# Four engines' loops written out in a ten-stage transformer kernel

## The chip, the cores and the metric

The kernel runs on one core of a Trainium2 chip. The metric is the device time of one execution in microseconds (us), the median of three runs.

## The reference, cut to what matters

Two layers follow one another on 2048 tokens of width 256. Each is a sandwich: half of a feed-forward network (FFN), an attention, half of the same FFN again, each behind a layer norm and added to the running `x`. The layer-0 FFN squares a ReLU, the layer-1 FFN uses GELU with biases; the order of the two FFNs in the middle follows from the lines.

```python
x = x + 0.5 * _L0_ffn_ref(_layernorm(x), w_fc, w_proj)      # 640 hidden, relu squared
x = x + _L0_attn_ref(_layernorm(x), w_qkv, w_proj)          # 16 heads of 16, 2 x 1024 tokens
x = x + 0.5 * _L0_ffn_ref(_layernorm(x), w_fc, w_proj)
x = x + 0.5 * _L1_ffn_ref(_layernorm(x), w1, b1, w2, b2)    # 1024 hidden, exact gelu
x = x + _L1_attn_ref(_layernorm(x), wq, wk, wv, wo)         # 32 query heads, 8 key heads
x = x + 0.5 * _L1_ffn_ref(_layernorm(x), w1, b1, w2, b2)
```

## The kernel before

All of `x` stays in SBUF, and every engine runs its own instruction stream through ten phases; semaphores order the streams. An FFN takes the tokens in 4 groups of 512: TensorE makes hidden tiles of 128x512 in PSUM, ScalarE applies the nonlinearity and makes a half-precision copy, VectorE makes the rest of the split, and TensorE multiplies both parts back into the model width. The first attention (`mix`) takes 8 steps (`half`), each of them one pair of token tiles: TensorE scores, ScalarE exponentials, TensorE values, while VectorE finds the maxima for the next step and TensorE turns queries, keys and values for the next two. Steps 0 to 5 run in a loop of three rounds of two steps, whose index is held in a register; steps 6 and 7 are written out, and prepare one and no following step. The FFN phases loop over groups (`Fori`), with the last group, on VectorE the last two, written out; the first FFN is written out on VectorE, ScalarE and GpSimd but loops on TensorE. The layer-1 attention is written out in full.

Of the kernel before, what the change touches and what calls it, by code (L numbers as in the profile page):

```python
# [31 lines left out]
GROUPS = NT // GT  # L32
# [15 lines left out]
MIXES = NT // 2  # L48
# [91 lines left out]
def before(j, used):  # L140


    steps = [n for n, b in enumerate(used * 2) if b == used[j] and n < j + len(used)]
    return j + len(used) - steps[-1]
# [77 lines left out]
def macaron_kernel(nc, x, apart, fc0, down0, fc1, down1, b1, b2, qkv0, wo0, qkv1, wo1, out):  # L222
    phases = plan()

    with ExitStack() as ctx:
# [9 lines left out]
        def view(t, at, *dims):  # L235

            return bass.AP(t, at, [[t.shape[1], P], *[list(d) for d in dims]])
# [226 lines left out]
        def _(pe):  # L464
# [9 lines left out]
            def ffn(k):  # L474
                W, V, nb, hid = up[k.layer], down[k.layer], k.nb, HID[k.layer]

                def hidden(g, j):

                    b = k.banks[j]

                    pe.wait_ge(s["t_ready"], k["t_ready"] + g * nb + j - before(j, k.banks) + 1)
                    for c in range(DC):
                        if j == 0:
                            pe.wait_ge(s["xl_ready"], k["xl_ready"] + g * DC + c + 1)
                        for n, part in enumerate((XH, XL)):
                            mm = pe.matmul(C[:, b * BANK:(b + 1) * BANK],  # L486
                                           W[:, c * hid + j * P:c * hid + (j + 1) * P],
                                           part[:, c * GTOK:(c + 1) * GTOK],
                                           start=(c == 0 and n == 0), stop=(c == DC - 1 and n == 1))
                    mm.then_inc(s["h_ready"], 1)  # L490

                def to_model(g, j):

                    if j == 0:
                        pe.wait_ge(s["resid"], k["resid"] + g)
                    pe.wait_ge(s["ul_ready"], k["ul_ready"] + g * nb + j + 1)
                    for t in range(GT):
                        for n, part in enumerate((UH[k.rings[j]], UL[k.rings[j]])):

                            mm = pe.matmul(B[:, t * D:(t + 1) * D], part[:, t * P:(t + 1) * P],  # L500
                                           V[:, j * D:(j + 1) * D],
                                           start=(j == 0 and n == 0 and t % 2 == 0),
                                           stop=(j == nb - 1 and n == 1), skip_group_check=True)
                    mm.then_inc(s["down_done"], 1)

                def group(g, last):
                    for j in range(nb):

                        if j + 2 < nb:
                            hidden(g, j + 2)  # L510
                        elif not last:
                            hidden(g + 1, j + 2 - nb)
                        if j + 3 == nb and not last:
                            transposes(k, g + 1)
                        elif j + 3 == nb and k.next:
                            transposes(k.next, 0)
                        to_model(g, j)

                if not k.primed:
                    transposes(k, 0)  # L520
                if k is not phases[0]:
                    pe.wait_ge(s["resid"], k["resid"] - 1)
                hidden(0, 0)
                hidden(0, 1)
                if k is phases[0]:
                    pe.wait_ge(up_down_ready, 2)
                with pe.Fori(0, GROUPS - 1) as g:
                    group(g, False)
                group(GROUPS - 1, True)

# [261 lines left out]
            def mix(k):  # L792
# [177 lines left out]
                    if c in (1, 3, 5, 6):  # L970
                        {1: turn_v, 3: blocks_v, 5: turn_q, 6: turn_k}[c](c // 5)
                turn_m(0)
                with pe.Fori(0, MIXES // 2 - 1) as r:
                    w = pe.snap(r * 2)
                    half(w, 0, 2)
                    half(w + 1, 1, 2)
                half(MIXES - 2, 0, 1)
# [56 lines left out]
        def _(act):  # L1034
# [8 lines left out]
            def ffn(k):  # L1043
                def group(g, last):
                    for j in range(k.nb):
                        n, b, t = g * k.nb + j, k.banks[j], k.rings[j]
                        act.wait_ge(s["h_ready"], k["h_ready"] + n + 1)

                        act.wait_ge(s["down_done"], k["down_done"] + n - before(j, k.rings) + 1)
                        src = C[:, b * BANK:(b + 1) * BANK]  # L1050
                        if k.layer == 0:
                            nc.scalar.activation(T[t], src, ACT.Relu, scale=RSCALE).then_inc(s["t_ready"], 1)
                            act.wait_ge(s["t_ready"], k["t_ready"] + n + 1)
                            nc.scalar.activation(U[t], T[t], ACT.Square).then_inc(s["u_done"], 1)
                            act.wait_ge(s["u_done"], k["u_done"] + n + 1)
                        else:
                            nc.scalar.activation(T[t], src, ACT.Gelu, bias=b1s[:, j:j + 1]).then_inc(s["t_ready"], 1)  # L1057
                            act.wait_ge(s["t_ready"], k["t_ready"] + n + 1)
                        nc.scalar.activation(UH[t], (U if k.layer == 0 else T)[t], ACT.Copy).then_inc(s["uh_ready"], 1)  # L1059
                        if j + 2 == k.nb and not last:  # L1060
                            split_high(k, g + 1)
                        elif j + 2 == k.nb and k.next:
                            split_high(k.next, 0)

                nc.scalar.preload_act_table(ACT.Exp if k.layer == 0 else ACT.Gelu)
                if not k.primed:
                    split_high(k, 0)
                if k is phases[0]:
                    for g in range(GROUPS - 1):
                        group(g, False)  # L1070
                        if g == 1:
                            weights_high(0)
                else:
                    with act.Fori(0, GROUPS - 1) as g:
                        group(g, False)
                group(GROUPS - 1, True)

# [86 lines left out]
            def mix(k):  # L1164
# [83 lines left out]
                blocks_v(0, 0)  # L1248
                turned_q(1, 1)
                turned_k(1, 1)  # L1250
                with act.Fori(0, MIXES // 2 - 1) as r:
                    w = act.snap(r * 2)
                    half(w, 0, 2)
                    half(w + 1, 1, 2)
                half(MIXES - 2, 0, 1)
# [42 lines left out]
        def _(dve):  # L1298
# [63 lines left out]
            def ffn(k):  # L1362
                def group(g, left):
                    ffn_group(k, g, left)

                dve.wait_ge(s["resid"], k["resid"])
                first_group(k)
                statistics(k, 1)
                with dve.Fori(0, GROUPS - 2) as g:
                    group(g, 2)  # L1370
                group(GROUPS - 2, 1)
                group(GROUPS - 1, 0)
# [109 lines left out]
            def mix(k):  # L1482
# [107 lines left out]
                    if c == 6:  # L1590
                        turned_k(1, 1)
                turned_m(0, 0)
                with dve.Fori(0, MIXES // 2 - 1) as r:
                    w = dve.snap(r * 2)
                    half(w, 0, 2)
                    half(w + 1, 1, 2)
                half(MIXES - 2, 0, 1)
# [118 lines left out]
        def _(pool):  # L1716
# [7 lines left out]
            def ffn(k):  # L1724
                def group(g, last):
                    if k.layer == 1:
                        pool.wait_ge(s["xn_ready"], k["xn_ready"] + g + 1)
                        xs = view(X, g * (GT * D), (D, GT), (1, D))
                        nc.gpsimd.tensor_tensor(xs, xs, view(b2h, 0, (0, GT), (1, D)), ALU.add)\
                            .then_inc(s["bias_added"], 1)  # L1730
                    if not last:
                        rsqrt(k, g + 1)
                    elif k.next:
                        rsqrt(k.next, 0)

                if not k.primed:
                    rsqrt(k, 0)
                if k.layer == 0:

                    for g in range(GROUPS - 1):  # L1740
                        rsqrt(k, g + 1)
                        if k is phases[0] and g == 0:
                            zero(KT, k_zeroed)
                            for t in MT:
                                nc.gpsimd.memset(t[:, :], 0.0).then_inc(k_zeroed, 1)
                            pool.wait_ge(k_zeroed, 4)
                        if k is not phases[0]:
                            pads_1(g)
                    rsqrt(k.next, 0)
                    return  # L1750
                with pool.Fori(0, GROUPS - 1) as g:
                    group(g, False)
                group(GROUPS - 1, True)

# [210 lines left out]
```

## Time and profile before

| what | value |
| --- | --- |
| time, median of 3 runs | 961.89 us (961.15 to 966.49) |
| the profiled execution | 964.93 us, span 963.2 us |
| busy, share of the span: TensorE, VectorE, ScalarE, GpSimd | 85%, 75%, 67%, 14% |
| chain that ended last: TensorE, VectorE, ScalarE, issue | 54%, 26%, 11%, 5% |
| instructions recorded | 24479 |
| instruction queues, two together | 89 packets, 1.26 MB |
| granted TensorE clock, 200 to 300 us / 300 to 400 us / 450 to 510 us | 0.98 / 1.00 / 0.76 |
| longest "issue" piece seen ahead of the first attention, at 119.18 us | 1.64 us |

The chain of waits is followed back from the last instruction; each of its pieces has a start, a length in us and the engine, tile and line that held up the end. "issue" is time in which an engine waited for nothing that the profile shows. The span is the traced part of one execution.

### The profile page before, as it was taken

The page shows a single profiled execution, that of the slowest core. Times are in us where ns is not written, and L with a number is a line of the kernel's source. Part 1 is how long each engine was busy: PE and PEld are TensorE (multiplying, and loading weights), DVE is VectorE, ACT ScalarE, POOL GpSimd, SP SyncE. Part 2 cuts the span into 40 slices and gives each one's busy share as a digit, 9 for nine tenths or more (in the row PEclk, how much of TensorE's full clock was granted, in tenths as well). Part 3 has the DMA queues.
Part 4 walks back from the last instruction along what each step waited for, and adds up shares of the span by engine and source line. Part 5 has one row for each costly group of instructions (what it writes and reads, how often), then busy time and mean ns, then how long its engine had stood idle before and what let it go on. Part 6 is the DMA issues. An engine that isn't in the chain of part 4 may idle for free.

```text
span 963.2 us, 24479 instructions
## 1 busy us (share of the span) xinstructions
PE 822.2 (85%) x9856; PEld 490.3 (51%) x9856; DVE 720.0 (75%) x1128; ACT 640.8 (67%) x1220; POOL 130.8 (14%) x208
## 2 busy tenths in 40 slices
PE   4888779898988888986889988988889888898897
PEld 2555466666655555642444444444444444456554
DVE  6768666666687777668898888888888888614764
ACT  7974445465547866652477778777877877764665
POOL 2204410000055232010000000000000000002320
PEclk9999889999999999997599999999999999989999
DMA  6000000000200000002000000000000000000001
GB/s 219 1 1 1 1 2 2 0 0 0 88 1 3 0 1 0 1 14 53 2 19 20 19 19 19 19 19 18 17 17 15 20 10 3 2 2 1 23 22 44
DMA packets 16009, 17.28 MB, mean 18 GB/s; under 512 B 5360, under 2 KB 12016, under 8 KB 15920
## 3 DMA queue, kind: packets, MB, share of 16 engines
q1 hardware_dynamic: 15920, 16.01, 5.9%
q8 instruction: 65, 1.06, 0.5%
q14 instruction: 24, 0.20, 0.1%
HBM read 7.35 MB, written 2.10 MB: 10 GB/s over the span
## 4 chain that ended last, share of the span: by engine, by line
PE 54%; DVE 26%; ACT 11%; issue 5%; POOL 1%; DMA 1%; SPq 1%; DVEq 0%; ACTq 0%; POOLq 0%
PE C L729 13%; DVE NMP L1439 9%; PE C L713 7%; PE B L500 6%; PE C L486 4%; ACT work L1155 4%; PE A L806 4%; PE C L564 3%; DVE work L1347 3%; DVE bn L1302 3%; DVE X L1336 2%; PE C L878 2%; ACT KT L1155 2%; PE C L858 2%; DVE KT L1485 2%
## 5 line engine op out<-in xcount | busy, mean ns | idle before, releaser
L1155 ACT ACTIVATE work<-C 128x512 f32<-128x512 f32 (+1 forms) x428 | 209.8, 561 | 82.7 <-PE C L713 82.7
L1439 DVE TENSOR_REDUCE NMP<-A 128x2 f32<-128x1024 f32 (+4 forms) x160 | 177.8, 1111 | 24.0 <-PE A L595 23.3
L1439 DVE TENSOR_REDUCE NMP<-B 128x2 f32<-128x1024 f32 (+4 forms) x160 | 177.8, 1111 | 23.5 <-PE B L595 23.5
L713 PE MATMUL C<-KA 32*128 32x128 f16 (+3 forms) x1152 | 164.1, 277 | 17.6 <-ACT work L1155 10.9
L713 PEld LDWEIGHTS C<-KA 32*128 32x128 f16 x1152 | 70.4, 93 | 128.2 <-ACT work L1155 79.0
L1155 ACT ACTIVATE KT<-C 128x512 f32<-128x512 f32 (+1 forms) x212 | 105.4, 558 | 31.4 <-PE C L713 31.3
L486 PE MATMUL C<-work,up_w 128*128 128x512 f16 x416 | 110.6, 388 | 6.5 <-DVE up_w L1706 4.7
L729 PE MATMUL C<-work,VG 128*32 128x128 f32 (+3 forms) x1536 | 108.1, 395 | 8.5 <-ACT OT L1142 6.5
L500 PE MATMUL B<-down_w,work 128*128 128x256 f16 x640 | 84.1, 275 | 27.0 <-DVE work L1347 26.2
L500 PEld LDWEIGHTS B<-down_w,work 128*128 128x128 f16 x640 | 60.1, 98 | 59.3 <-DVE work L1347 35.4
L1347 DVE TENSOR_TENSOR work<-work 128x512 f16<-128x512 f32 x80 | 63.2, 806 | 33.2 <-ACT work L1059 33.2
L595 PE MATMUL A<-KA 32*128 32x128 f16 (+3 forms) x576 | 65.0, 284 | 7.7 <-DVE NMP L1439 6.6
L595 PE MATMUL B<-KA 32*128 32x128 f16 (+3 forms) x576 | 64.3, 283 | 7.6 <-DVE NMP L1439 6.8
L1799 POOL CAST AH<-ON 128x256 f16<-128x256 f32 x16 | 6.6, 412 | 414.0 <-DVE ON L1460 414.0
L486 PEld LDWEIGHTS C<-work,up_w 128*128 128x128 f16 x416 | 39.4, 100 | 43.3 <-DVE work L1323 11.0
L1199 ACT ACTIVATE work<-C 128x512 f32<-128x512 f32 x64 | 37.5, 598 | 31.7 <-PE C L863 30.8
L729 PEld LDWEIGHTS C<-work,VG 128*32 128x32 f32 x1536 | 37.6, 110 | 38.1 <-issue 23.3
L729 PE MATMUL C<-KT,VG 128*32 128x128 f32 (+3 forms) x768 | 53.7, 396 | 3.7 <-ACT OT L1142 3.0
L1057 ACT ACTIVATE work<-C,b1s 128x512 f32<-128x512 f32 x48 | 33.0, 687 | 35.2 <-PE C L486 24.5
L1059 ACT ACTIVATE work<-work 128x512 f16<-128x512 f32 x80 | 50.4, 630 | 2.5
L1514 DVE TENSOR_REDUCE NM<-B 128x4 f32<-128x512 f32 x64 | 42.6, 686 | 11.0 <-PE B L841 10.7
L1313 DVE SCALAR_TENSOR_TENSOR work<-X,mv,rstd 128x256 f32<-128x256 f32 x96 | 43.3, 513 | 6.0 <-POOL rstd L1722 6.0
(223 smaller groups left out, 1423.5 us busy)
## 6 DMA issues: line engine op xcount, KB each, us to landing
KA<-QA SPq DMA_DIRECT2D x48, 64.0 KB
KA<-QA SPq DMA_DIRECT2D x96, 32.0 KB
X<-x SPq DMA_DIRECT2D x4, 512.0 KB, 8.4
out<-X SPq DMA_DIRECT2D x4, 512.0 KB, 3.0
QA<-fc SPq DMA_DIRECT2D x1, 1024.0 KB, 5.0
QA<-down SPq DMA_DIRECT2D x1, 1024.0 KB, 7.5
KA<-NMT SPq DMA_DIRECT2D x64, 2.0 KB
VS<-qkv SPq DMA_DIRECT2D x1, 768.0 KB, 8.8
```

The source lines that it names most:

```text
L486: mm = pe.matmul(C[:, b * BANK:(b + 1) * BANK], W[:, c * hid + j * P:c * hid + (j + 1) * P], part[:, c * GTOK:(c + 1) * GTOK], start=(c == ...
L500: mm = pe.matmul(B[:, t * D:(t + 1) * D], part[:, t * P:(t + 1) * P], V[:, j * D:(j + 1) * D], start=(j == 0 and n == 0 and t % 2 == 0), s ...
L595: mm = pe.matmul(dst[:, h * BANK + o:h * BANK + o + w], queries_of(2 * pair + h, b, qt * P, P), keys_of(2 * pair + h, b, lo, w), start=(u ...
L713: mm = pe.matmul(C[:, o:o + w], keys_of(h, b, kt * P, P), queries_of(h, b, qh * BANK + q, w), start=(n == 0 and SETS[x] not in DIAGONAL), ...
L729: mm = pe.matmul(C[32 * h:32 * h + 32, 3 * BANK + q:3 * BANK + q + w], VG[i % 2][:, kt * 32:kt * 32 + 32], PR1[n % 3][:, h * BANK + o:h * ...
L806: mm = pe.transpose(A[:, :].bitcast(F16)[:, h * P:(h + 1) * P], seen(src, at + h * step, (1, P)), ident16[:, :])
L1059: nc.scalar.activation(UH[t], (U if k.layer == 0 else T)[t], ACT.Copy).then_inc(s["uh_ready"], 1)
L1155: nc.scalar.activation(PR1[n % 3][:, h * BANK:h * BANK + w], C[:, st % 3 * BANK:st % 3 * BANK + w], ACT.Exp, scale=float(HD1) ** -0.5).the ...
L1313: op = nc.vector.scalar_tensor_tensor(out=XN[:, t * D:(t + 1) * D], in0=view(X, g * (GT * D) + t * D, (1, D)), scalar=mv[:, t * 2:t * 2 + ...
L1347: nc.vector.tensor_tensor(UL[t], (U if k.layer == 0 else T)[t], UH[t], ALU.subtract)\
L1439: nc.vector.tensor_reduce(dst, src, AX_X, ALU.max, negate=True).then_inc(s["slot_free"], 1)
L1514: nc.vector.tensor_reduce(NM[:, c * CHUNK:(c + 1) * CHUNK], view(B, c % 2 * BANK, (P, CHUNK), (1, P)), AX_X, ALU.max, negate=True).then_in ...
```

## The change

Every remaining loop of the four compute engines becomes a Python loop: its body is emitted once for each round, and the step or group number is a constant in every semaphore wait and address, where it was computed in a register. The order of operations, their shapes and their waits stay.

```diff
--- before.py
+++ after.py
@@ -524,7 +524,7 @@
                 hidden(0, 1)
                 if k is phases[0]:
                     pe.wait_ge(up_down_ready, 2)
-                with pe.Fori(0, GROUPS - 1) as g:
+                for g in range(GROUPS - 1):
                     group(g, False)
                 group(GROUPS - 1, True)
 
@@ -970,8 +970,8 @@
                     if c in (1, 3, 5, 6):
                         {1: turn_v, 3: blocks_v, 5: turn_q, 6: turn_k}[c](c // 5)
                 turn_m(0)
-                with pe.Fori(0, MIXES // 2 - 1) as r:
-                    w = pe.snap(r * 2)
+                for r in range(MIXES // 2 - 1):
+                    w = r * 2
                     half(w, 0, 2)
                     half(w + 1, 1, 2)
                 half(MIXES - 2, 0, 1)
@@ -1071,7 +1071,7 @@
                         if g == 1:
                             weights_high(0)
                 else:
-                    with act.Fori(0, GROUPS - 1) as g:
+                    for g in range(GROUPS - 1):
                         group(g, False)
                 group(GROUPS - 1, True)
 
@@ -1248,8 +1248,8 @@
                 blocks_v(0, 0)
                 turned_q(1, 1)
                 turned_k(1, 1)
-                with act.Fori(0, MIXES // 2 - 1) as r:
-                    w = act.snap(r * 2)
+                for r in range(MIXES // 2 - 1):
+                    w = r * 2
                     half(w, 0, 2)
                     half(w + 1, 1, 2)
                 half(MIXES - 2, 0, 1)
@@ -1366,7 +1366,7 @@
                 dve.wait_ge(s["resid"], k["resid"])
                 first_group(k)
                 statistics(k, 1)
-                with dve.Fori(0, GROUPS - 2) as g:
+                for g in range(GROUPS - 2):
                     group(g, 2)
                 group(GROUPS - 2, 1)
                 group(GROUPS - 1, 0)
@@ -1590,8 +1590,8 @@
                     if c == 6:
                         turned_k(1, 1)
                 turned_m(0, 0)
-                with dve.Fori(0, MIXES // 2 - 1) as r:
-                    w = dve.snap(r * 2)
+                for r in range(MIXES // 2 - 1):
+                    w = r * 2
                     half(w, 0, 2)
                     half(w + 1, 1, 2)
                 half(MIXES - 2, 0, 1)
@@ -1748,7 +1748,7 @@
                             pads_1(g)
                     rsqrt(k.next, 0)
                     return
-                with pool.Fori(0, GROUPS - 1) as g:
+                for g in range(GROUPS - 1):
                     group(g, False)
                 group(GROUPS - 1, True)
```

## Rows read from the trace of the kernel before

**Rows 1.** Chain of waits, looped steps of the first attention (start us, us, what).

```profile
220.57 0.81 PE A L825 x32
...
236.01 1.11 PE A L806 x8
...
240.57 0.81 PE A L825 x32
```

**Rows 2.** The same chain, from the last looped step into the written-out one.

```profile
255.83 0.61 PE A L806 x8
...
259.61 0.81 PE A L825 x32
```

**Rows 3.** The same chain, second layer-0 FFN, one ScalarE copy in each group.

```profile
313.74 0.60 ACT work L1040
...
325.50 0.61 ACT work L1040
...
337.24 0.46 ACT work L1040
```

## The prediction

> Where the change acts, TensorE and the engines that feed it bound the kernel in turn. In the first attention the chain of waits goes from TensorE to VectorE and back, so register work in front of a matmul or transpose counts where TensorE has just been released and its queue holds nothing ready. The change removes that register work and the branches; matmuls, copies, waits and their order stay.
>
> The attention carries the sum. A looped step, from one turning of the value blocks to the next, takes 240.57 - 220.57 = 20.00 us [rows 1]. The next, whose end is already issued by written-out code, takes 259.61 - 240.57 = 19.04 us [rows 1, 2]. Half a microsecond of the 0.96 us lies in eight transposes that start right behind VectorE's key copies: 1.11 us with register addresses [rows 1], 0.61 us with constants [rows 2]. Six steps run in the loop and one crossing already has the short form, so five are left: 5 x 0.96 = 4.8 us, and I add an estimated 0.8 us for smaller register work inside the six steps.
>
> The FFNs give little. A looped group of the second layer-0 FFN takes 325.50 - 313.74 = 11.76 us, the group written out on VectorE 337.24 - 325.50 = 11.74 us [rows 3]: the register work hides behind running instructions. For the looped groups of four FFNs together I put 0.9 us.
>
> Sum: 4.8 + 0.8 + 0.9 = 6.5 us, so 961.9 - 6.5 = 955.4 us.
>
> The strongest way to a slower end is that straight code must be fetched all the time where a loop body could be kept: if each of the six steps stalls once for as long as the 1.64 us issue piece ahead of the attention, 9.8 us come back and the time is about 965.2 us.
>
> I predict 955.4 us, with a range of 950.5 to 960 us; the chances are 0.66 for faster by over 0.5%, 0.27 for within 0.5% and 0.07 for slower.

## The result and the profile after

With all loops written out the kernel takes 948.69 us (median of 4 runs, 947.21 to 951.52) against 963.51 us before (4 runs, 961.15 to 966.49); the ratio is 0.9848, with a 95% interval from 0.9809 to 0.9887. The profiled execution took 947.21 us, its span 945.4 us, 17.8 us under the span of before. The two medians lie 14.8 us apart; both kernels scatter by several microseconds, and the last section shows how the scatter goes with TensorE's granted clock. The ratios in this document leave out executions that fell into a slower state with a lower granted clock.

The head of the page after the change, with TensorE's granted clock in 40 slices and the two instruction queues of its parts 2 and 3:

```profile
span 945.4 us, 23325 instructions
PE 803.1 (85%) x9856; PEld 480.5 (51%) x9856; DVE 718.4 (76%) x1128; ACT 639.7 (68%) x1220; POOL 131.6 (14%) x208
...
PEclk9999989999999999996699999999999999999999
...
q8 instruction: 78, 1.28, 0.6%
q14 instruction: 25, 0.20, 0.1%
```

The work is the same in number on every engine. 1154 fewer instructions are recorded: the compute engines' register arithmetic and branches are gone, and some semaphore instructions have come in. The straight code costs 14 more instruction packets, 0.22 MB.

Where the time came from is read off by laying marks of the two chains of waits beside each other. The 32 matmuls on L825 turn the value blocks once in each step of the first attention. This is the chain of the kernel after (start us, us, what): its first and its seventh mark, and of steps 3 and 4, between the marks, the pieces in which TensorE turns queries, keys and values on L806, with the first copies behind them:

```profile
140.20 0.81 PE A L825 x32
...
191.73 0.81 PE A L825 x32
...
196.87 0.91 PE A L806 x16
...
201.60 0.91 PE A L806 x16
...
205.13 0.61 PE A L806 x8
...
208.91 0.81 PE A L825 x32
...
214.05 0.91 PE A L806 x16
...
214.98 1.23 DVE QT L1485
...
218.78 0.91 PE A L806 x16
...
219.71 1.22 DVE KT L1485
...
222.31 0.61 PE A L806 x8
...
226.09 0.81 PE A L825 x32
...
243.28 0.81 PE A L825 x32
```

The first mark in the chain of before is this one:

```profile
140.08 0.81 PE A L825 x32
```

A step takes 226.09 - 208.91 = 17.18 us; before it took 20.00 us [rows 1]. From the first of these marks to the seventh it is 243.28 - 140.20 = 103.08 us, and before 259.61 - 140.08 = 119.53 us [rows 2]: 16.45 of the 17.8 us lie in these six intervals.

The FFN hardly moved. This is the second layer-0 FFN after the change, the marks that answer to [rows 3]:

```profile
297.57 0.61 ACT work L1040
309.31 0.61 ACT work L1040
321.04 0.46 ACT work L1040
```

A group that was looped takes 11.74 us where it took 11.76 us.

Inside a step, the chain of before with the pieces that the turning touches is this (step 4, start us, us, what):

```profile
225.79 0.54 PE A L806 x8
...
226.38 1.12 PE A L806 x8
...
227.53 0.05 DVE QT L1485
...
228.67 1.89 DVE NM L1514 x3
...
231.42 0.74 PE A L806 x8
...
232.21 1.03 PE A L806 x8
...
233.26 1.22 DVE KT L1485
...
234.49 1.24 DVE KT L1485
235.73 0.28 issue
...
237.12 0.20 issue
237.32 0.43 PE C L878 x8
```

Three stretches get shorter. From the queries' transposes to the next maxima on VectorE: 228.67 - 225.79 = 2.88 us before; after, 2.15 us (214.05 to 216.20 us, where that reduction starts). From the keys' transposes to VectorE's copy of them: 1.84 us before, 219.71 - 218.78 = 0.93 us after. From the end of the key copies to the next value matmuls (L878), with the values' transposes between: 1.59 us before, 0.74 us after. That is 0.73 + 0.91 + 0.85 = 2.49 of the 2.82 us of a step. The first two stretches begin with transposes of L806; the third holds eight of them (1.11 us [rows 1]), behind 0.28 us of "issue". Forty of a step's 48 transposes stand on this chain. The eight on the first half of the values run beside VectorE's key copies and end at nearly the same moment: 234.54 + 1.11 = 235.65 us on the timeline, where the copies end at 235.73 us. In the step before, the chain runs through them.

The transposes of that line in the looped steps, before: "PEld" is TensorE's weight load, "PEldq" its sequencer; the columns are count, shortest, median and longest ns, first and last start in us, forms.

```profile
L806 PEldq FUSED_REGOPS  x144: 46/46/51, 164.8 to 247.1; - x144
L806 PEld LDWEIGHTS A<-ident,QA x80: 95/96/98, 165.3 to 247.2; 128*128 x80
...
L806 PEldq ALU_OP  x80: 32/32/32, 170.9 to 252.9; - x80
```

Between these transposes the sequencer works out the next source address: 224 register instructions for 240 transposes, 46 ns or 32 ns each. After the change there is none. This is how the timeline shows the 16 transposes of a step's queries before:

```profile
225.63 1.86 PE L806 MATMUL A<-ident,QA 128*128 128x128 f16 x16
```

and after:

```profile
213.88 1.06 PE L806 MATMUL A<-ident,QA 128*128 128x128 f16 x16
```

The queries' 16 take 1.86 us before and 1.06 us after, those of its keys 1.97 and 1.06 us, each 8 of its values 1.11 and 0.61 us: 0.80 + 0.91 + 2 x 0.50 = 2.71 us for 48 transposes, or 56 ns each.

### The profile page after: what moved, and what is told of

Its sections match the earlier page's. It is cut to its first block, busy times and chain, and to the rows that moved or that the text cites. A ratio compares the mean times of both kernels' runs of the same rounds, so it can differ in the third digit from the quotient of the medians.

```text
span 945.4 us, 23325 instructions
## 1 busy us (share of the span) xinstructions
PE 803.1 (85%) x9856; PEld 480.5 (51%) x9856; DVE 718.4 (76%) x1128; ACT 639.7 (68%) x1220; POOL 131.6 (14%) x208
## 4 chain that ended last, share of the span: by engine, by line
PE 53%; DVE 29%; ACT 11%; issue 4%; POOL 1%; DMA 1%; SPq 0%; DVEq 0%; ACTq 0%; POOLq 0%
PE C L729 13%; DVE NMP L1439 9%; PE C L713 7%; PE B L500 6%; PE C L486 4%; ACT work L1155 4%; PE C L564 3%; DVE work L1347 3%; DVE bn L1302 3%; DVE X L1336 2%; PE A L806 2%; DVE work L1323 2%; ACT KT L1155 2%; PE C L878 2%; DVE KT L1485 2%
```

## The experiments

Theory A: the register address of each of those 48 transposes is what a looped step pays for. Rivals: B, register work on VectorE and ScalarE; C, waits against register values and branches on TensorE; D, the FFN loops. The kernel before took 965.67 us, the median of its 19 executions beside the first four runs and again of its 13 beside the fifth.

**The attention's loop written out on TensorE alone** (`pe_mix`).

```diff
 # TensorE, mix(k), on the kernel before
-                with pe.Fori(0, MIXES // 2 - 1) as r:
-                    w = pe.snap(r * 2)
+                for r in range(MIXES // 2 - 1):
+                    w = r * 2
```

> The kernel before, with the loop over the first attention's steps written out on TensorE alone; ScalarE and VectorE keep their loops and registers, and all FFN loops stay. Theory A (register work on TensorE sets the step): nearly all of the measured 14.8 us come back, so about 949 us, and the step from one turning of the value blocks to the next falls from 20.0 us to about 17.2 us. Rival B (register work on VectorE and ScalarE behind their waits sets the step): at most 3 us are gained, so 960 us or more.

Measured: 945.92 us, ratio 0.9804 (0.9760 to 0.9848). The chain of waits, steps 3 and 4:

```profile
194.24 0.81 PE A L825 x32
211.51 0.81 PE A L825 x32
228.77 0.81 PE A L825 x32
```

A step takes 17.26 to 17.27 us. TensorE's part alone gives all that can be measured, so B can hold no more than the 0.09 us by which these steps stay above 17.18 us.

**The loop written out on ScalarE and VectorE, kept on TensorE** (`act_dve_mix`): the same edit, on the other two engines.

> The reverse: the loop over the first attention's steps written out on ScalarE and VectorE, and kept on TensorE. Theory A: within 2 us of the kernel before, 961 to 965 us, step about 20.0 us. Rival B: about 950 us, step near 17.5 us.

Measured: 966.52 us (963.06 to 978.16), ratio 1.0038 (1.0003 to 1.0073). The same marks:

```profile
182.22 0.81 PE A L825 x32
202.21 0.81 PE A L825 x32
222.12 0.81 PE A L825 x32
```

Steps of 19.99 and 19.91 us, the first at a granted clock of 0.91, the second at full clock: B falls.

**All loops kept, the transposes' source fixed** (`fixed_source`). In the loop the transposes always read the tiles of step 2, and the step's own tiles are left out.

```diff
 # TensorE, turn(), on the kernel before
-                    at = w * (step * HEADS0)
+                    at = (w if isinstance(w, int) else 2) * (step * HEADS0)
```

> The kernel before with all its loops, branches and register waits; in the looped steps of the first attention the transposes that turn queries, keys and values read the tiles of step 2, at constant addresses, in place of the tiles of the step's own number. Theory A in its narrow form (the register address of each of the 48 transposes of a step is what costs): the step falls by 2.4 to 2.6 us to about 17.5 us and the time to about 949 to 951 us. Rival C (the waits with register values and the loop's branches on TensorE cost as much or more): less than half of it, 956 us or more.

Measured: 956.08 us (948.09 to 961.48), ratio 0.9887 (0.9822 to 0.9951). The time sits at the edge that was set for C, and cannot decide; the steps can. These are three of its steps, from one turning of the value blocks to the next (length first, the granted clock last but two):

```profile
174.67:192.03 17.36, 15.09 (x256) 11.54 (x257) 13.00 (x22) 10.65 (x19) 0.00 (x0) 1.00 0.00 0
192.03:210.32 18.29, 16.43 (x256) 12.99 (x256) 13.00 (x22) 10.65 (x19) 0.00 (x0) 0.91 0.00 0
210.32:227.68 17.36, 15.10 (x257) 11.53 (x256) 13.00 (x22) 10.65 (x19) 0.00 (x0) 1.00 0.00 0
```

At full clock a step takes 17.36 us, with the loop, its branches and every register wait in place: 2.64 of 2.82 us are gone. The step of 18.29 us ran at a granted clock of 0.91. What the run lost against the written-out kernels lies behind the attention, where the clock stayed at half for longer: each stretch of 10 us from 440 to 490 us has a granted clock of 0.50. C keeps the rest: 17.36 - 17.27 = 0.09 us of a step.

**Only the FFN loops written out** (`ffn_only`): the four `Fori` over groups become `range`, the attention's loops stay.

> Only the FFN loops written out, on all four engines; the first attention keeps its loops. By the two traces a group of an FFN gains 0.02 to 0.1 us, so 0 to 1.5 us in all: 962 to 963.5 us. The forecast put 0.9 us on this part. Rival D (the FFN loops carry a good part of the 14.8 us): 959 us or less.

Measured: 971.83 us, ratio 1.0051 (1.0016 to 1.0087), so above what was expected, and slower. Its attention steps are those of before (223.29 - 203.33 = 19.96 us, 243.29 - 223.29 = 20.00 us). From the first group mark of the second layer-0 FFN to the last looped one of the layer-1 FFN it takes 392.47 - 316.41 = 76.06 us; the kernel before took 390.23 - 313.74 = 76.49 us, the whole change 373.65 - 297.57 = 76.08 us. So the loops' part is 0.4 us here, as expected, and D falls. The added time lies elsewhere: its span is 6.5 us longer than that of before, 2.67 us of it ahead of the first of these marks and 4.26 us behind the last, where the granted clock is 0.73 from 403 to 525 us against 0.86 from 400 to 520 us before (last section).

**The whole change, with register addresses put back** (`reg_address`): a register that holds zero is added to the step of the transposes' sources.

```diff
 # TensorE, on the kernel after
-                    at = w * (step * HEADS0)
+                    at = (zero_reg[0] + w) * (step * HEADS0)
...
+                zero = pe.alloc_register("zero_step")
+                pe.reg_mov(zero, 0)
+                zero_reg[0] = pe.snap(zero, min_val=-1, max_val=0)
                 for r in range(MIXES // 2 - 1):
```

> The whole change, with one part of it taken back: in the six steps that were looped, the source address of the 48 transposes that turn queries, keys and values comes from a register again (its value is zero, plus the constant of the step), with one register instruction in front of each transpose. No loop, no branch and no wait on a register's value is left. Theory A in its narrow form: the step goes from 17.18 us back to 19.6 to 19.9 us (with fixed sources it had fallen by 2.64 us), so the time to 961 to 966 us. Rival C (the waits with register values and the branches are needed for the loss): the step stays under 18.3 us and the time under 956 us.

Measured: 962.09 us (ten executions, 957.72 to 975.82), ratio to the kernel before 0.9967 (0.9930 to 1.0005), where the whole change gave 0.9848. The seven executions that the ratio keeps have a median of 958.76 us, below the 961 us expected and above the 956 us of C. The profiled execution was the longest of the ten (975.82 us, mean clock 0.935), so its steps are read one by one with their clock; this is the answer by stretches for three of them:

```profile
163.00:182.54 19.54, 17.52 (x257) 12.88 (x256) 12.99 (x22) 10.77 (x19) 0.00 (x0) 1.00 0.01 2
182.54:202.60 20.06, 18.34 (x257) 13.98 (x257) 12.99 (x22) 10.77 (x19) 0.00 (x0) 0.91 0.01 2
202.60:222.27 19.67, 17.57 (x256) 12.87 (x256) 13.00 (x22) 10.77 (x19) 0.00 (x0) 1.00 0.01 2
```

At full clock two steps are 19.54 and 19.67 us, 2.36 and 2.49 us above 17.18 us, where 19.6 to 19.9 us was expected; the register records are again 144 of 46 ns and 80 of 32 ns for 240 transposes. With no loop and no register wait left, the addresses alone bring 84 to 88% of the step's loss back. Making them constant had removed 2.64 us, or 94%; what makes up the 0.15 to 0.28 us between the two no run separates.

## Why the gain was more than twice the forecast

The forecast was 955.4 us, with a range down to 950.5 us; the kernel took 948.69 us, 14.8 us less than before where 6.5 us had been put. The direction, the place and the kind of cause were right: register work on TensorE in the first attention. The size of the attention's term was wrong.

**The main cause.** In the looped first attention TensorE turned (transposed) queries, keys and values by 48 transposes in each step, and in front of nearly each a register instruction worked out its source address. A transpose came out some 56 ns longer for it, and nearly all of that lay on the path, since VectorE's copies and TensorE's own next matmuls wait for these transposes. A step went from 20.00 to 17.18 us. With the loop, branches and register waits kept and only these addresses made constant, it took 17.36 us; with the whole change made and only these addresses put back into a register, 19.54 to 19.67 us.

**The step that failed: "5 x 0.96 = 4.8 us".** This was the gain put on five looped steps of the attention; these five went from 100.49 to 85.89 us, a gain of 14.60 us. The forecast took as written out the interval that led from the last looped step into the first written-out one: 19.04 us against 20.00 us. But the turning of queries and keys belongs to the end of the earlier step, which was still in the loop. Of the three turnings only that of the values had constants there, so the difference showed about a third of what an interval gains, and this sixth interval, for which the forecast put nothing of its own in the sum, gained 1.85 us itself (19.04 to 17.19 us). The trace of before held the rest: by its timeline the queries' 16 transposes of a looped step took 1.86 us, and the 8 on the values' second half 1.11 us with registers and 0.61 us with constants, a difference that the forecast itself named as "half a microsecond" for eight. Six eights in each step at that price are 3 us, against 2.71 us measured for these transposes and 2.82 us for the step. Counting the instructions of the kind, and not trusting a neighbouring interval, gives the right size.

**"An estimated 0.8 us for smaller register work inside the six steps"** was where the two other turnings should have stood. The six intervals gained 16.45 us, where the attention's two terms made 5.6 us.

**"The FFNs give little", 0.9 us,** held: from the first group mark of the second layer-0 FFN to the last looped one of the first layer-1 FFN the gain is 76.49 - 76.08 = 0.41 us, between the group marks of the last FFN (939.17 - 904.57) - (921.45 - 887.28) = 0.43 us. With only the FFN loops written out the first of these intervals came out the same as with the whole change, 76.06 us.

**The rival, a fetch stall of 1.64 us in each of six steps,** did not come: the instruction queues moved 14 packets more, and the six steps in straight code take 17.17 to 17.19 us each at full clock, shorter than every looped one.

**Register work on the other engines** gave nothing that can be measured: with ScalarE's and VectorE's loops written out and TensorE's kept, the looped steps stayed at 19.9 to 20.3 us and the kernel took 966.52 us beside 965.67 us. The pieces called "issue" in front of VectorE's reductions (0.64 us before) lay behind a copy of 1.23 us that was running at that time. With TensorE's attention loop alone written out the kernel took 945.92 us beside 965.67 us, with those pieces still there (0.64 to 0.65 us): that edit alone gives as much as the whole change did.

**The granted clock** does not carry the gain. In the two profiled executions it is alike where it falls lowest, 0.86 from 400 to 520 us before and 0.84 from 384 to 503 us after, and 16.45 of the 17.8 us lie in the six attention steps, which ran at 0.91 to 1.00 before and at full clock after.

The Trainium skill's page "Perfetto Trace Analysis", section "Sequencer Loop", says that a sequencer reads one instruction after the other, queues those for its engine and executes control instructions itself. The trace agrees: register records of 46 ns and 32 ns stand on TensorE's sequencer between the weight loads, and without them the same transposes run 56 ns closer together.

## What to carry to other kernels

In a register-indexed loop, count the instructions that take their address from the register, not the loops: here 48 small transposes per step carried 2.4 to 2.6 of 2.8 us, and everything else that the loops brought, branches and register waits among it, the 0.2 to 0.5 us that are left. Price such an instruction where the same one also stands with a constant, and before taking an interval as the written-out form, list which of its instructions still come from the loop's body. Loops around long instructions, as in the FFN groups of this kernel, gained 0.02 us a group (layer 0, 11.76 to 11.74 us) to 0.2 us a group (the last FFN, of layer 1, 17.30 to 17.09 us) from being written out.

## What the runs showed of the hardware

TensorE's clock moves the total by more than some of these edits. Around the start of the layer-1 attention, where TensorE waits for VectorE's maxima (5.5 to 5.7 us busy of 10 before), it falls to half (1.2 GHz in place of 2.4) and stays there for a time that differs between executions. The kernel before, in stretches of 10 us (PE busy comes second, the granted clock last but two):

```profile
440.00:450.00 10.00, 5.54 (x79) 2.63 (x75) 9.79 (x10) 2.33 (x4) 0.00 (x0) 0.72 0.30 71
450.00:460.00 10.00, 5.69 (x42) 1.67 (x36) 9.93 (x13) 0.00 (x0) 0.00 (x0) 0.50 0.07 16
...
470.00:480.00 10.00, 9.47 (x126) 5.39 (x118) 6.73 (x6) 5.58 (x12) 0.00 (x0) 0.57 0.01 2
...
490.00:500.00 10.00, 9.74 (x202) 6.04 (x199) 8.83 (x10) 7.74 (x18) 0.00 (x0) 1.00 0.17 42
```

With only the FFN loops written out:

```profile
450.00:460.00 10.00, 6.09 (x52) 2.32 (x50) 10.00 (x10) 0.00 (x0) 0.00 (x0) 0.50 0.20 46
...
470.00:480.00 10.00, 9.49 (x110) 5.68 (x109) 7.47 (x8) 5.91 (x14) 0.00 (x0) 0.50 0.00 0
...
490.00:500.00 10.00, 9.50 (x72) 2.94 (x72) 6.72 (x8) 5.45 (x12) 0.00 (x0) 0.50 0.02 2
500.00:510.00 10.00, 9.97 (x150) 6.36 (x146) 5.83 (x6) 5.48 (x13) 0.00 (x0) 0.55 0.17 42
```

The clock came back shortly before 480 us in the first and shortly before 510 us in the second. TensorE was busy for 9.5 and 10.0 us of the 10 us in which it came back; in the second it had been busy for 9.5 us of the 10 us from 470 us on too, and the clock stayed at half there for some 30 us more.

The total of an execution goes with the clock. With only the FFN loops written out one execution at a mean clock of 0.963 took 961.23 us and those at 0.944 to 0.948 took 971.0 to 973.8 us. Of the 19 executions of the kernel before beside it, those at 0.963 to 0.966 took 960.3 to 963.6 us and those at 0.952 took 967.2 to 968.1 us; the order is not strict, as one of 968.84 us had 0.959. The kernel whose transposes always read the tiles of step 2 took 948.09 us at 0.962 and 961.48 us at 0.945. Whether an edit ahead of this place makes the long stretch likelier, or it only fell so in these executions, was not tried and stays open; so the slower median of the FFN-only kernel is not put down to its loops.

The Trainium skill's page "TensorE: Matmul & The Clock Gate", Part 1, names two states of this clock, half and full; the stretches above that lie wholly in one state read 0.50 and 1.00.
